# Graph network block: counts and flags worked out inside a gather pass, and a table written in groups of four blocks

### What is the reference?

```python
edge_index = jnp.stack([src, dst])
# each layer: x = layernorm(x + layer(x))
# layer 0
msgs = edge_val[:, None] * x[edge_col]
agg = segment_sum(msgs, edge_row, num_segments=N_NODES) @ W.T
# layer 1: twice (widths 128 and 64) gcn_conv, batch_norm over the nodes, relu; then a dense product
h = x @ W                                  # s, d: the edges and one loop for each node
deg = segment_sum(ones, d, num_segments=n); dinv = rsqrt(max(deg, 1))
out = segment_sum(h[s] * (dinv[s] * dinv[d])[:, None], d, num_segments=n) + b
x = relu(batch_norm(out, g, be))
...
return relu(concatenate([x0, x1, x2], axis=1) @ Wfc + bfc)
# layer 2: agg = segment_sum(edge_weight * x[src], dst); h = (1 + eps) * x + agg; relu(h @ w1 + b1) @ w2 + b2
# layer 3: gcn_conv (width 256), layer_norm, relu
```

### Which lines change?

The overflow flag and the turn counts are no longer worked out between the steps of the pipeline after layer 0, but at steps 1, 2, 4, 6, 8 and 10 of T1's gather pass. The two maxima over the partitions are TensorE transposes of broadcast columns into PSUM bank 7 and a VectorE reduction, in place of GpSimd's instruction. The read of the number of turns into registers (`m`) moves from the head of every `hybrid` to its `rounds`. T2 is made four blocks at a time: four products into one PSUM bank, one scaling (VectorE, by a broadcast degree), one copy to the high part (VectorE), one subtraction (GpSimd), one copy to the middle part (ScalarE), one subtraction to the low part (VectorE) and one store.

```diff
--- before.py
+++ after.py
@@ -821,7 +821,7 @@
     s_hg = [[count(f"s_hg{i}{half}") for half in "ab"] for i in range(RING)]
     s_hS, s_hpe, s_hacc, s_hqa, s_hdn = (count(n) for n in ("s_hS", "s_hpe", "s_hacc", "s_hqa", "s_hdn"))
 
-    def hybrid(table, width, acc, nw, loops, Tv, loads, Gv, Ab, counts, per=4, split=3, weighted=False, paced=None, steps=None, by_rows=None, beside=None, pairs=2):
+    def hybrid(table, width, acc, nw, loops, Tv, loads, Gv, Ab, counts, per=4, split=3, weighted=False, paced=None, steps=None, by_rows=None, beside=None, pairs=2, between=None):
 
         H, F = max(1, width // 128), min(128, width)
         cold = list(range(BND[nw] // CG, NG - 1))
@@ -833,9 +833,6 @@
         G0 = [[s.n for s in ss] for ss in s_hg]
         L0 = [s_al[i].n for i in range(3)]
         hits = S if weighted else OH
-        m = nc.values_load(ctl[0:1, loops:loops + 1], engines=LOOP, min_val=1, max_val=1 << 24,
-                           skip_runtime_bounds_check_because="worked out from the edges")
-
         def gather(i):
 
             if i >= RING:
@@ -974,7 +971,7 @@
                     skip_runtime_bounds_check_because="held under LAST")[1]
             if i + 1 < n:
                 onehot(i + 1)
-            if i == 2 and steps is None:
+            if i == 2 and steps is None and between is None:
                 remains()
             for q in range(nq):
                 if by_rows is None:
@@ -1001,6 +998,10 @@
 
         def rounds():
 
+            for e in (pool, pe):
+                s_d.by(e)
+            m = nc.values_load(ctl[0:1, loops:loops + 1], engines=LOOP, min_val=1, max_val=1 << 24,
+                               skip_runtime_bounds_check_because="worked out from the edges")
             with nc.Fori(0, m, engines=LOOP):
                 at = nc.values_load_multi_w_load_instructions(
                     ctl[0:1, 3:4], engines=[ET.DVE], min_val=0, max_val=NG - 1, skip_runtime_bounds_check_because="held under NG")[1][0]
@@ -1103,6 +1104,8 @@
             sums(i)
             if beside is not None and 0 <= i - LEAD < NT:
                 beside(i - LEAD)
+            if between is not None and i in between:
+                between[i]()
             for x in range(2 if steps is not None else 0):
                 tail(lambda t: ready(t) + 2 <= i)
         if steps is not None:
@@ -1864,13 +1867,16 @@
 
     left, most = bst[:, 0, 0:3], bst[:, 1, 0:3]
 
+    def add_flags():
+
+        link(v.tensor_reduce(okf[:, 0:1], full[:, :], AX.X, ALU.add))
+
     def overflowed():
-        link(v.tensor_reduce(okf[:, 0:1], full[:, :], AX.X, ALU.add))
-        s_d.by(pool)
-        s_par.on(pool.partition_all_reduce(okf[:, 1:2], okf[:, 0:1], 128, RMAX))
-
-    def covered():
+
+        s_d.by(pe)
+        s_par.on(pe.transpose(PS[7][:, 0:128], okf[:, 0:1].broadcast_to([128, 128]), ident[:, :]))
         s_par.by(v)
+        link(v.tensor_reduce(okf[:, 1:2], PS[7][:, 0:128], AX.X, ALU.max))
         link(v.tensor_scalar(okf[:, 0:1], okf[:, 1:2], 0.0, None, ALU.is_le))
         link(v.tensor_scalar(cov[:, :], cov[:, :], okf[:, 0:1], None, ALU.mult))
 
@@ -1880,24 +1886,25 @@
             link(v.tensor_reduce(left[:, i:i + 1], cur[:, :, :], AX.XY, ALU.max))
         return f
 
-    def furthest():
-        s_d.by(pool)
-        s_par.on(pool.partition_all_reduce(most, left, 128, RMAX))
-
     def turns():
+
+        start_rounds()
+        s_d.by(pe)
+        for i in range(3):
+            ins = pe.transpose(PS[7][:, 128 * i:128 * i + 128], left[:, i:i + 1].broadcast_to([128, 128]), ident[:, :])
+        s_par.on(ins)
         s_par.by(v)
+        link(v.tensor_reduce(most, PS[7][:, 0:384].rearrange("p (k n) -> p k n", k=3), AX.X, ALU.max))
         link(v.tensor_scalar(ctl[0:1, 0:3], most[0:1, :], float(-W), float(W), ALU.max, ALU.add))
         link(v.tensor_scalar(ctl[0:1, 0:3], ctl[0:1, 0:3], 7, None, ALU.logical_shift_right))
         link(v.tensor_scalar(ctl[0:1, 0:3], ctl[0:1, 0:3], float(NG), 1.0, ALU.mult, ALU.add))
 
-    between = {12: overflowed, 16: covered, 19: beyond(0), 22: beyond(1), 25: beyond(2), 26: furthest, 30: turns}
     pipeline([(0, load_sums), (2, add_pairs), (3, add_last), (4, turn_sums), (5, sums_out), (6, degree_inverses), (7, spread_degrees), (8, degrees_out), (4, residual(a["xpad"])),
               (6, multiply(lambda t: [(sumT[:, t % 4, h, 0:rows(t)], W0[:, h, :]) for h in range(2)], lambda t: s_ca.of(pe, t))),
               (7, add_residual(ZR0))]
              + normalise(8, ZR0, 0, s_z, s_nm)
              + [(14, store(ZR0, X1)), (14, transpose(lambda t: zs(ZR0, t), s_nm)), (15, turned(xT))]
-             + table_rows(16, T1, 128, lambda i, t: xT[:, i, cols(t)], [W1[:, 0, :], W1[:, 1, :]], lambda t: (s_tc.of(pe, t), s_dr.of(sc, t)), queue=sc),
-             between)
+             + table_rows(16, T1, 128, lambda i, t: xT[:, i, cols(t)], [W1[:, 0, :], W1[:, 1, :]], lambda t: (s_tc.of(pe, t), s_dr.of(sc, t)), queue=sc))
 
 
     s_do.by(v)
@@ -1933,10 +1940,73 @@
 
     hybrid(T1, 128, lambda lo: accT[:, 0, bass.ds(lo, W)], NWIN, 0,
            lambda part, h, b: T1a[:, b, 128 * part:128 * part + 128] if part < 2 else T1b[:, b, :],
-           load_first, ring(3136, 128), buffers(6208), Ad)
+           load_first, ring(3136, 128), buffers(6208), Ad,
+           between={1: add_flags, 2: overflowed, 4: beyond(2), 6: beyond(1), 8: beyond(0), 10: turns})
     batch_norm(x1T, 128, vec1)
-    pipeline([(0, rectify(x1T, 128))]
-             + table_rows(1, T2, 64, lambda i, t: accT[:, 0, cols(t)], [W2[:, :]], lambda t: s_rl.of(pe, t // 4)))
+    XQ = XS.rearrange("p r d -> p (r d)").rearrange("p (r b n) -> p r b n", r=4, b=4)
+    TQ = S16[:, 0:3072].rearrange("p (r b n) -> p r b n", r=4, b=4)
+    s_hi = s_xs
+
+    def four(u):
+
+        return min(4, NT - 4 * u), rows(4 * u)
+
+    def rectify_four(u):
+        rectify(x1T, 128)(4 * u)
+
+    def four_products(u):
+        nb, r = four(u)
+        s_rl.of(pe, u)
+        if u >= 2:
+            s_hs.of(pe, u - 2)
+        for b in range(nb):
+            ins = pe.matmul(PS[6 + u % 2][0:r, 64 * b:64 * b + 64], accT[:, 0, cols(4 * u + b)], W2[:, :], start=True, stop=True)
+        s_h.mark(u, ins)
+
+    def four_scaled(u):
+        nb, r = four(u)
+        s_h.of(v, u)
+        if u >= 4:
+            s_lo.of(v, u - 4)
+        got = PS[6 + u % 2][0:r, 0:64 * nb].rearrange("p (b n) -> p b n", n=64)
+        s_hs.mark(u, v.tensor_tensor(XQ[0:r, u % 4, 0:nb, :], got, dnm[0:r, 4 * u:4 * u + nb].unsqueeze(2).broadcast_to([r, nb, 64]), ALU.mult))
+
+    def four_high(u):
+        nb, r = four(u)
+        s_hs.of(v, u)
+        if u >= 4:
+            s_ts[u % 4].of(v, u - 4)
+        s_hi.mark(u, v.tensor_copy(TQ[0:r, u % 4, 0:nb, 0:64], XQ[0:r, u % 4, 0:nb, :]))
+
+    def four_rest(u):
+        nb, r = four(u)
+        s_hi.of(pool, u)
+        s_r1.mark(u, pool.tensor_tensor(XQ[0:r, u % 4, 0:nb, :], XQ[0:r, u % 4, 0:nb, :], TQ[0:r, u % 4, 0:nb, 0:64], ALU.subtract))
+
+    def four_middle(u):
+        nb, r = four(u)
+        s_r1.of(sc, u)
+        s_md.mark(u, sc.activation(TQ[0:r, u % 4, 0:nb, 64:128], XQ[0:r, u % 4, 0:nb, :], ACT.Identity))
+
+    def four_low(u):
+        nb, r = four(u)
+        s_md.of(v, u)
+        s_lo.mark(u, v.tensor_tensor(TQ[0:r, u % 4, 0:nb, 128:192], XQ[0:r, u % 4, 0:nb, :], TQ[0:r, u % 4, 0:nb, 64:128], ALU.subtract))
+
+    def four_out(u):
+        nb, r = four(u)
+        s_lo.of(sp, u)
+        to = T2[512 * u:512 * u + 128 * (nb - 1) + r, :]
+        to = to.rearrange("(b p) n -> p b n", p=128) if nb > 1 else to.unsqueeze(1)
+        s_ts[u % 4].mark(u, sp.dma_start(to, TQ[0:r, u % 4, 0:nb, :]), 16)
+
+    fours = (NT + 3) // 4
+    steps_of_four = [(0, rectify_four), (1, four_products), (2, four_scaled), (3, four_high), (4, four_rest), (5, four_middle),
+                     (6, four_low), (7, four_out)]
+    for n in range(fours + 7):
+        for lag, f in reversed(steps_of_four):
+            if 0 <= n - lag < fours:
+                f(n - lag)
     for e in (pool, v, sp):
         for s in s_ts:
             s.by(e)
```

### What does the profiler show before the change?

How to read it: one execution, slowest core, us unless ns; L and a number is a source line. 1 busy time by engine, 2 the same in 40 slices (tenths; PEclk the granted TensorE clock), 3 DMA queues, 4 the chain that set the end, 5 groups by cost and what they waited for, 6 DMA issues and landing times. The chain is left out here.

```text
span 3633.2 us, 59856 instructions
## 1 busy us (share of the span) xinstructions
PE 2859.5 (79%) x19197; PEld 2115.9 (58%) x19214; DVE 1975.7 (54%) x6744; ACT 1296.7 (36%) x3619; POOL 2459.9 (68%) x2275
## 2 busy tenths in 40 slices
PE   3999887778888737889957985847888776499995
PEld 2777665556666626644435874436667675366654
DVE  6888776777777527522233333523444465235567
ACT  3566675677878715500040000600111132001123
POOL 1877877776776745577736775857777775577774
PEclk9999998989999958999967998569999988699997
DMA  7677677778888757778725775654555454777774
GB/s 273 85 148 135 102 151 147 148 136 191 176 172 187 160 121 225 233 221 240 232 83 160 228 220 147 191 188 151 164 179 179 148 166 132 252 233 245 248 243 145
DMA packets 499792, 652.73 MB, mean 180 GB/s; under 512 B 80686, under 2 KB 441564, under 8 KB 494748
## 3 DMA queue, kind: packets, MB, share of 16 engines
q0 software_dynamic: 153600, 258.41, 33.9%
q1 hardware_dynamic: 272030, 331.80, 28.3%
q10 hardware_dynamic: 73854, 58.70, 5.0%
HBM read 434.19 MB, written 214.52 MB: 179 GB/s over the span
## 5 line engine op out<-in xcount | busy, mean ns | idle before, releaser
L1583 POOL DMA_INDIRECT A<-rows_buf,big x572 | 900.3, 1574 | 376.0 <-DMA A<-rows_buf,big 147.6
L845 POOL DMA_INDIRECT rows_buf<-T,idx x888 | 845.9, 953 | 296.9 <-issue 272.0
L933 PE MATMUL PSA<-S,rows_buf 128*128 128x128 bf16 (+2 forms) x5904 | 582.8, 255 | 236.5 <-DMA rows_buf<-X,idx 103.6
L933 PEld LDWEIGHTS PSA<-S,rows_buf 128*128 128x128 bf16 (+2 forms) x5904 | 523.7, 143 | 319.1 <-DMA rows_buf<-X,idx 88.3
L845 POOL DMA_INDIRECT rows_buf<-X,idx x528 | 506.9, 960 | 178.1 <-issue 157.2
L995 DVE TENSOR_TENSOR accT<-PSA,accT 128x256 f32 (+2 forms) x354 | 132.5, 374 | 889.5 <-PE PSA L933 883.2
L1447 DVE TENSOR_TENSOR accT<-PSA,accT 128x392 f32 (+5 forms) x366 | 239.7, 655 | 177.8 <-issue 55.5
L1287 PE MATMUL PSA<-XRS,rows_buf 128*128 128x256 f32 x1144 | 309.6, 395 | 5.8 <-ACT rows_buf L1297 5.8
L796 ACT ACTIVATE accT<-accT,vec 128x500 f32<-128x500 f32 (+3 forms) x26 | 17.7, 694 | 695.9 <-DVE accT L794 695.9
L1297 ACT ACTIVATE rows_buf<-PSA 128x512 f32<-128x512 f32 x286 | 167.9, 594 | 202.1 <-PE PSA L1287 168.1
L1287 PEld LDWEIGHTS PSA<-XRS,rows_buf 128*128 128x128 f32 x1144 | 207.7, 195 | 31.1 <-issue 7.8
(11 more groups left out here) (307 smaller groups left out, 5919.4 us busy)
## 6 DMA issues: line engine op xcount, KB each, us to landing
XRS<-Ad SPq DMA_DIRECT2D x128, 512.0 KB
Ad<-accT SPq DMA_DIRECT2D x28, 1568.0 KB, 7.0
rows_buf<-Ad SPq DMA_DIRECT2D x72, 512.0 KB
XRS<-in_xpad SPq DMA_DIRECT2D x192, 128.0 KB, 4.2
A<-accT SPq DMA_DIRECT2D x3, 6272.0 KB
Awd<-accT SPq DMA_DIRECT2D x6, 3136.0 KB, 10.0
rows_buf<-T,idx POOLq DMA_INDIRECT x888
rows_buf<-A SPq DMA_DIRECT2D x24, 512.0 KB, 5.8
```

Source lines behind the costliest of these rows:

```text
L845: s_hg[i % RING][j // 2].on(pool.indirect_dma_start(Gv(i % RING, j), None, table, bass.IndirectOffsetOnAxis(idx[:, c:c + 1], 0)), 16)
L933: last = pe.matmul(PS[i % 2][0:F, W * h:W * h + W], Gv(i % RING, j)[:, o:o + F], hits[:, i % SRING, j, :], start=j + part == 0, stop=j == ...
L1583: pool.indirect_dma_start(A, bass.IndirectOffsetOnAxis(tgt[:, c:c + 1], 0), G[:, i % RING, j, :], None, compute_op=ALU.add).then_inc(s_k[n ...
```

### How long did it take before?

| | before |
|---|---|
| median of 3 runs | 3638.59 us |
| profiled execution | 3634.47 us, span 3633.2 us |
| TensorE busy | 2859.5 us (79%) |
| VectorE busy | 1975.7 us (54%) |
| ScalarE busy | 1296.7 us (36%) |
| GpSimd busy | 2459.9 us (68%) |
| DMA | 652.73 MB, mean 180 GB/s |

### Faster or slower?

Run time went down by 1.6%.

The changed kernel takes 3578.84 us (median of 8 runs, 3576.31 to 3582.74) against 3638.18 us (median of 8 runs): a ratio of 0.9838 with a 95% interval of 0.9828 to 0.9849, 59 us or 1.6% faster. The forecast was 3605 us with a range of 3590 to 3622 us: the direction was right, the gain nearly twice as large as forecast. The profiled execution of the kernel before, 3634.47 us, is 3.7 us faster than its median, so gains read from traces come out somewhat smaller than those of the medians.

A forecast was written before the change was run, and what follows sets the result against it. The prediction took the pipeline after layer 0 as bound by its engines in order, T2 by ScalarE, then TensorE, T1's pass by GpSimd's gathers: 3638.6 - 24 - 14 + 4 = 3605 us, range 3590 to 3622 us.

The forecast's parts named there:

- three kinds of idle time of ScalarE: Pipeline after layer 0: two all-reduces and VectorE's turn counts, three times over, leave idle time; removing it takes out 33 us.
- took 9 us off: Pipeline after layer 0: DMA loads ahead during stalls at 266 GB/s, so part is regained; 24 us counted of 33.
- charged 4 us: T1's gather pass, which receives the work: 3 us lost, and 1 us for the registers' read behind it.
- The 3 us for TensorE's stalls: T1's gather pass: three blocks of VectorE work and two round trips hold TensorE up; four buffers absorb most, 3 us lost.
- reading the turns behind the pass: Behind T1's pass: the read of the turns into registers costs 1 us.
- 2.67 us for four blocks' products: Making T2 in fours: TensorE binds at 2.67 us for four blocks, at the low clock of 1.2 GHz.
- added 5 us: Making T2: about 5 us of filling and draining beside 13 x 2.3, some 33 to 35 us.
- 22 us in case the clock rose to 2.4 GHz: Making T2: if denser work brings TensorE to 2.4 GHz, it takes about 22 us.
- a gain of 14 us: Making T2 in fours: 29 us counted where it took 43 us, so 14 us gained.
- The way to the other side: Loads pace the layer-0 pipeline (5 us gained), T2 gives 8, the pass gives back 15: 3641 us; same 0.09, slower 0.03.

### Why the forecast had the way right and the size wrong

**The main cause.** The forecast was 3605 us (range 3590 to 3622), measured were 3578.8 us after 3638.2 us. The kernel got 59 us faster mainly because stalls in a pipeline in which every block passes through every engine in order are gone (36 us), and because T2's blocks are handled four at a time (16.5 us). The first was stalls of two kinds. GpSimd's instruction for a maximum over the partitions takes 0.38 us, but GpSimd stood still for 7.06 and 7.33 us around the first and for 5.70 and 9.00 us around the second, and ScalarE behind it for 11.00 and 9.37 us; with these two instructions alone replaced by TensorE transposes and a VectorE reduction, at the same place, the steps of 12.57 and 11.63 us fell to 1.88 and 4.27 us, the stretch by 20.4 us (2.9 us of them an earlier rise of TensorE's clock in that execution), and the kernel took 3612.7 us beside 3640.1 us. The other kind is VectorE's work on the turn counts, three pieces of 7.3, 6.0 and 5.9 us from first to last instruction, between steps of 2.36 us; it kept its steps of 8.00, 5.64 and 6.73 us in that kernel, and they vanished only when it moved into the gather pass. With the counts and the flag changed and T2 as before the kernel took 3598.8 us (41.3 us faster), with T2's groups of four alone 3619.5 us (20.6 us faster).

**The stalls: summed rightly, then discounted wrongly.** The forecast added three kinds of idle time of ScalarE, 11.0 + 9.4 + 3 x 4.3 = 33 us, from the trace; measured were 36.0 us. What the sum left out can be seen in part: TensorE's granted clock was 0.82 on average in the stretch with the stalls and 1.00 without them, and the step right behind the first stall took 3.63 us, not 2.36 us; what the clock alone cost isn't separated. Then it took 9 us off, because DMA already moved 266 GB/s after a stall, so that blocks loaded ahead during a stall might have regained part of it. This is the largest step that failed. Little was regained: those steps of the kernel before that were shorter than the changed kernel's were so by 0.36 us at most and by 2.8 us in all. Nor did the loads set a limit. In the changed kernel DMA moved 370 to 380 GB/s in the same stretch, with TensorE busy 40.00 of 40 us. With half of the partial sums not loaded, at 239 to 259 GB/s, the steps were not shorter (2.44 against 2.36 us a block). A rate seen in one window shows what was asked for there, not a limit; that TensorE, VectorE and ScalarE were each busy nine tenths of that same window was the better sign, and it was in the same row.

**The pass that receives the work: charged 4 us, and it cost 0.8 to 3.4 us.** T1's pass went from 326.1 to 326.9 us, and to 327.4, 327.8 and 329.5 us in three other kernels with the same work in it, though VectorE's busy time in it rose from 84 to 97 us. That GpSimd's gathers bind there was right: 260 gathers at 1.25 us are 325 us. It is borne out by the run in which GpSimd's own instructions for the maxima were put into that pass: two gaps of 8.1 and 5.2 us between gathers made the pass 13.2 us longer; in both GpSimd waited for a value of VectorE's. The 3 us for TensorE's stalls were too many for the changed kernel's own execution and lie within what the four executions show. That the buffers gathered ahead cover TensorE's waits fits with TensorE being busy 290 of 327 us, but no run separates it. Of the 4 us, 1 was for reading the turns behind the pass; that later read turned out to save about 1.5 us ahead of layer 2 (VectorE's idle time there 3.38 us in each kernel that reads late, 4.85 us and more in each that reads early).

**T2: the right engine, two errors that cancelled.** The forecast had ScalarE bind before, at 39.59 busy of 43 us, and TensorE after. Both are right. It took 2.67 us for four blocks' products from the trace, multiplied 13 groups by 2.3 us (a figure that it doesn't derive) and added 5 us, 33 to 35 us in all at 1.2 GHz; it went part of the way to 22 us in case the clock rose to 2.4 GHz, and came to 29 us in place of 43, a gain of 14 us. The row of 2.67 us is a merged one, of eight matmuls issued between waits for ScalarE. Back to back, the 98 matmuls of all 49 blocks took 21.10 us, 1.7 us for four blocks, and the granted clock stayed at 0.50. Measured over the whole stretch, it is 29.7 us where it was 46.2 us, a gain of 16.5 us. That 29 us came so close is luck: the products' term was too large (30 us against 21.1), what comes before and behind them too small (5 us against 8.6), and the higher clock that was half allowed for didn't come. What is behind TensorE's last product, 7.8 us until the first gather (four more operations, the store and its landing), is a part that the groups of four can't shorten.

**The sum.** The 25 us between the forecast's gain of 34 us (24 + 14 - 4) and the 59.3 us measured are 9 us of a wrong discount, 3 us of stalls counted short, 2.2 us charged to the pass and not paid in the profiled execution, 2.5 us for T2, 1 us charged for the late read and about 1.5 us that it gave. Some 6 us are left: nearly 2 us of them because the medians lie further apart than the profiled spans (59.3 and 57.6 us), and 4 to 5 us behind the second batch norm, which no part of the edit explains. Layer 2's stretch was 2.9 us shorter in the changed kernel's execution, but it spread over 5 us among kernels that are the same there.

**The way to the other side** supposed a pipeline paced by its loads and a pass that gives back 15 us. Neither came about: in the changed kernel no load held TensorE up but that of the last block, and the pass gave back 0.8 us, in no run with TensorE's maxima more than 3.4 us.

### What carries over to other kernels?

In a pipeline where all engines take part in order for each block, whatever of an insertion between two steps exceeds the slack of a step is paid; read it from the distances between the same instruction in successive blocks, and move such work to a pass that another engine bounds. A small GpSimd instruction can need another configuration than its neighbours: look for MODIFY_POOL_CONFIG in the whole trace, and count the idle time behind each of them, not the length of the instruction. A row that merges matmuls issued between waits overstates what they cost back to back, and neither a DMA rate seen in a window nor a short wait for a load shows that loads set the pace; a run with half of the loads does.

### What was not expected of the hardware?

The way back from GpSimd's maximum is paid by the next ordinary operation, and not before it. Directly before an addition or a subtraction the stop was 7.33 us and 9.00 us, each begun by a MODIFY_POOL_CONFIG. Before an indirect DMA it was 0.19 and 0.15 us, with none, and a second maximum among gathers needed no new configuration either; there the MODIFY_POOL_CONFIG came 281 us after the last maximum, ahead of T2's first subtraction, in a stretch in which GpSimd had nothing to do, and cost nothing. The same way back stands in every one of these kernels ahead of the first addition of the layer-0 pipeline: the changed kernel takes a maximum on GpSimd at 1290.5 us, then gives out indirect DMAs alone, and the MODIFY_POOL_CONFIG comes at 1327.5 us, 7.7 us ahead of that addition, while the first loads are under way (6.7 us from issue to landing). Behind it the changed kernel has none, though GpSimd goes from subtractions to gathers and back several times. And TensorE's clock stayed at 1.2 GHz (granted 0.50) through 21 us in which its rows show no gap, in the 128x64 products of T2, while in the layer-0 pipeline it was at 1.00 throughout 1371 to 1425 us.
